# One opening block with eight banks, and the second attention's context made behind the scan

**Profile.** The page is one execution under the profiler, slowest core; times in us unless marked ns, Lnnn a source line. Parts: engine busy times, 40 slices in busy tenths (PEclk is TensorE's granted clock), DMA queues, the critical chain, the costliest instruction groups (busy, mean ns, idle before and its releaser), DMA issues.

```text
span 708.9 us, 18437 instructions
## 1 busy us (share of the span) xinstructions
PE 565.3 (80%) x6129; PEld 461.8 (65%) x6144; DVE 481.4 (68%) x1350; ACT 435.4 (61%) x913; POOL 362.3 (51%) x646
## 2 busy tenths in 40 slices
PE   3796999998997715999849999996987873399990
PEld 1485778776775615999735776764665652299990
DVE  6653468888687452555458999985899986155554
ACT  1453278886684323888526767665786852388872
POOL 5711434665488573566535434321454867355661
PEclk9997569998798756999959999999899997599995
DMA  7749980000000012222190000000000001122216
GB/s 199 223 152 336 337 281 1 2 3 2 9 16 25 24 41 54 77 70 72 38 366 22 2 2 2 2 2 1 2 3 10 25 24 41 51 75 72 72 44 189
DMA packets 42169, 52.66 MB, mean 74 GB/s; under 512 B 11277, under 2 KB 37213, under 8 KB 41789
## 3 DMA queue, kind: packets, MB, share of 16 engines
q1 hardware_dynamic: 33277, 40.04, 18.0%
q0 software_dynamic: 4544, 9.35, 4.0%
q10 hardware_dynamic: 4256, 2.10, 1.0%
HBM read 41.04 MB, written 28.22 MB: 98 GB/s over the span
## 4 chain that ended last, share of the span: by engine, by line
PE 22%; POOL 17%; issue 14%; DVE 13%; DMA 3%; ACT 2%; SPq 0%; POOLq 0%; ACTq 0%; DVEq 0%
POOL yo L1592 10%; PE p_pT L1432 6%; PE p_s L1418 3%; PE p_o L1458 3%; POOL xs L1131 3%; PE p_o L1463 3%; DVE x_prob L1177 3%; DVE x_inv L1184 2%; POOL to_row L1587 2%; DVE x_top L1167 2%; PE p_s L1409 2%; DMA back<-yo 1%; PE p_s L1700 1%; ACT x_pT L1325 1%; DMA xs<-send,x_index 1%
## 5 line engine op out<-in xcount | busy, mean ns | idle before, releaser
L1592 POOL DMA_INDIRECT yo<-context,to_row x78 | 76.0, 975 | 65.6 <-POOL to_row L1587 51.4
L1654 ACT ACTIVATE context<-pack 128x1156 f32 x78 | 90.6, 1166 | 26.5 <-DVE context L1626 17.6
L1700 PE MATMUL p_s<-xT_f,context 128*128 128x128 f32 x624 | 85.8, 282 | 0.0
L1700 PEld LDWEIGHTS p_s<-xT_f,context 128*128 128x128 f32 x624 | 79.3, 199 | 0.0
L1131 POOL DMA_INDIRECT xs<-send,x_index x64 | 64.1, 1001 | 22.1 <-issue 15.9
L1619 DVE TENSOR_SCALAR context<-p_s,context 128x128 f32<-128x128 f32 x156 | 47.5, 346 | 34.1 <-PE p_s L1700 34.1
L1325 ACT ACTIVATE x_pT<-p_pT 128x512 f32<-128x512 f32 (+1 forms) x96 | 48.8, 524 | 28.4 <-PE p_pT L1432 26.1
L1661 ACT ACTIVATE context<-p_s,context 128x128 f32<-128x128 f32 x156 | 47.6, 355 | 21.6 <-PE p_s L1700 12.0
L1432 PE MATMUL p_pT<-sq,x_prob 128*128 128x128 f32 x320 | 54.4, 297 | 6.3 <-ACT x_pT L1325 5.5
L1167 DVE TENSOR_REDUCE x_top<-p_s 128x12 f32<-128x924 f32 (+2 forms) x48 | 46.9, 1006 | 15.9 <-PE p_s L1418 15.8
L1177 DVE TENSOR_TENSOR x_prob<-p_s,x_top 128x768 f32<-128x768 f32 (+2 forms) x96 | 50.0, 576 | 0.1
(11 more groups left out here) (257 smaller groups left out, 1498.6 us busy)
## 6 DMA issues: line engine op xcount, KB each, us to landing
xs<-in_blank SPq DMA_DIRECT2D x2, 8707.5 KB, 42.8
pack<-in_pack SPq DMA_DIRECT2D x16, 578.0 KB, 9.2
context<-xs SPq DMA_DIRECT2D x78, 64.5 KB, 1.8
back<-yo SPq DMA_DIRECT2D x6, 256.0 KB, 4.7
back<-yo ACTq DMA_DIRECT2D x6, 256.0 KB, 5.6
yo<-context,to_row POOLq DMA_INDIRECT x78, 2.3
x<-in_x SPq DMA_DIRECT2D x4, 256.0 KB, 4.4
xs<-send,x_index POOLq DMA_INDIRECT x64, 2.4
```

Source lines behind the costliest of these rows:

```text
L1592: nc.gpsimd.indirect_dma_start(yo[:, :], bass.IndirectOffsetOnAxis(to_row[:, n % NY, :], 0), y[:, n % NY, :], None).then_inc(y_stored[n % ...
L1654: nc.scalar.activation(ws[:, n % NW, :], pack[:, bass.ds(e, 1), :].rearrange("p a w -> p (a w)"), ACT.Copy).then_inc(ws_ready, 1)
L1700: ins = mm(p_h[n % 2][k // 2][:, P * (k % 2):P * (k % 2 + 1)], ws[:, n % NW, P * k:P * (k + 1)], xT[:, n % 2, :], start=True, stop=True)
```

**Starting point.**

- time, median of 3 runs: 710.86 us (709.66 to 713.04)
- the profiled execution, its own time: 711.03 us
- its span in the trace: 708.9 us
- mean granted TensorE clock: 0.877
- TensorE (PE) busy: 565.3 us, 80%
- VectorE (DVE) busy: 481.4 us, 68%
- ScalarE (ACT) busy: 435.4 us, 61%
- GpSimd (POOL) busy: 362.3 us, 51%
- chain that ended last: PE 22%, POOL 17%, issue 14%, DVE 13% of the span

**Reference program.**

```python
def _L0_attn_ref(in_seq, t_k, t_v, t_q, W1, b1, W2, b2):   # the scan
    def step(params, x):
        z, y = x @ t_k.T, x @ t_v.T
        grads = jax.grad(loss_fn)(params, z, y)            # of mean((recon(z) - y)**2)
        new_params = p - LR * g
        return new_params, _recon(new_params, x @ t_q.T)   # recon(z) = z + gelu(z@W1.T+b1)@W2.T + b2

def _L0_xattn_ref(x, context, mask, Wq, Wk, Wv, Wo, bo, g1, b1, g2, b2):
    xn, cn = _layer_norm(x, g1, b1), _layer_norm(context, g2, b2)
    q, k, v = xn @ Wq.T, cn @ Wk.T, cn @ Wv.T              # 16 heads of 8
    return softmax(where(mask, q k / sqrt(8), -inf)) v @ Wo.T + bo

x = x + _L0_attn_ref(_layernorm(x), ...)
x = x + _L0_xattn_ref(_layernorm(x), ctx_1024, mask_BxS2_bf1, ...)
x = x + _L0_ffn_ref(_layernorm(x), ...)                    # top 2 of 8 experts, 128 -> 512 -> 128
x = x + _L1_attn_ref(_layernorm(x), ...)                   # self attention with ALiBi
x = x + _L1_xattn_ref(_layernorm(x), ctx_1024, ctx_1024, mask_BxS2_ik0, ...)   # k, v from the context as it is
x = x + _L1_ffn_ref(_layernorm(x), ...)                    # again top 2 of 8
```

**Change tried.** The opening becomes one block with eight banks: two each for the turned x and for the turned query, one each for the other four products; the context's products reuse them. VectorE subtracts tk and tv inside the loop over x and casts the identity late, and it adds each query group between context statistics. Only attention 0's context is made there. Attention 1's (`second_context`) reads the transposed context from where the keys will lie, and its four groups run in the main block: ScalarE's copies in rounds 18 to 20, TensorE's groups 0 and 1 in rounds 21 and 23 and the others after the count, VectorE's group 0 in round 21 and the others after the routing table. GpSimd's writes that the scan needs stand in the opening. The DMAs that place the masks and blank the scatter buffer are issued from the main block. The "last" tile holds the last 16 keys instead of 13 keys and zeros, and the probabilities are stored to match.

```diff
-CONTEXT_LOADS = 6
+CONTEXT_LOADS = 4
...
-    "out"), (0, "e_"), (0, "dh"), (4, "tp2"), (8, "rank"), (2, "project"), ...
+    "out"), (0, "e_"), (0, "dh"), (4, "tp2"), ({0: 21, 1: 23}, "c1"), (8, "rank"), (2, "project"), ...
-    "da"), (8, "address"), (3, "shift"), (1, "count"), (0, "w1n"), (5, "rcount"), (0, "b1n"), (0, "w2Tn"))
+    "da"), (8, "address"), (3, "shift"), (1, "count"), (0, "w1n"), (5, "rcount"), (0, "b1n"), (0, "w2Tn"), ({0: 21}, "c1"))
-    "c_rturn"), (3, "exp"), (7, "c_rlg"))
+    "c_rturn"), (3, "exp"), (7, "c_rlg"), ({0: 18, 1: 19, 2: 20, 3: 20}, "c1"))
...
             @block.sync
             def _(sp):
+                sp.wait_ge(m["masks_made"], MASK_STEPS)
+                ...                              # 16 loads that place the masks, 2 that blank xs, as before
                 f0["sync"](sp)
...
             @block.gpsimd
             def _(pool):
                 pool.wait_ge(m["loaded_rest"], 16 * m["n_rest"])
-                for n in ("hT", "hqT"):
-                    nc.gpsimd.memset(m["scan_work"][n], 0.0).then_inc(m["scan_sems"]["set_up"], 1)
-                pool.wait_ge(m["scan_sems"]["set_up"], 2)
-                pool.wait_ge(m["masks_placed"], 64 * NG)
                 nc.gpsimd.memset(m["x_work"]["prob"][:, :, NH * KM:], 0.0).then_inc(m["x_sems"]["set_up"], 1)
                 nc.gpsimd.tensor_copy(m["send"][:, :, :, 0], m["token"][:, :, :]).then_inc(m["x_sems"]["set_up"], 1)
                 pool.wait_ge(m["x_sems"]["set_up"], 2)
-                for n, tile in enumerate((m["scan_work"]["hT"][HID:HID + 1, :], ...)):
-                    nc.gpsimd.memset(tile, 1.0).then_inc(m["scan_sems"]["set_up"], 1)
-                    pool.wait_ge(m["scan_sems"]["set_up"], n + 3)
...
                 x0["table"](dve)
+                for g in range(1, NB // 4):
+                    c1["vector"](dve)(g, g % 2)
                 f0["vector"](dve)
...
                 x0["count"](pe)
+                for g in range(2, NB // 4):
+                    c1["tensor"](pe)(g, g % 2)
+                pe.wait_ge(m["c1"]["read"], 3 * (NB // 4))
                 f0["tensor"](pe)
...
+            p_x = [ps(f"p_x{u}", pctx) for u in range(2)]
+            p_zT, p_qT, p_e0T, p_z = (ps(f"p_{n}", pctx) for n in ("zT", "qT", "e0T", "z"))
+            p_q = [ps(f"p_q{u}", pctx) for u in range(2)]
+            p_k, p_v, p_r = p_zT, [p_qT, p_e0T], [p_z, p_q[0]]
...
+                @block.vector
+                def _(dve):
+                    ...
+                    for g in groups:
+                        dve.wait_ge(loaded_x[g], 16)
+                        count(dve, *of_x, g)
+                        if g:
+                            norm_x(g - 1)
+                        if g == 1:
+                            dve.wait_ge(loaded_squares, 16)
+                            nc.vector.tensor_tensor(tkv[:, :], m["w"]("tk"), m["w"]("tv"), ALU.subtract).then_inc(tkv_ready, 1)
+                    norm_x(groups[-1])
+                    dve.wait_ge(loaded_c, 16)
+                    for g in groups:
+                        count(dve, *of_c, g)
+                        if g:
+                            norm_c(g - 1)
+                        dve.wait_ge(q_ready, g + 1)
+                        nc.vector.tensor_tensor(flat(x, g), p_q[g % 2][:, :], flat(x, g), ALU.add).then_inc(q_added, 1)
+                    norm_c(groups[-1])
+                    dve.wait_ge(m["loaded_context"], 16 * CONTEXT_LOADS)
+                    dve.wait_ge(v_zero, 1)
+                    for g in groups:
+                        dve.wait_ge(v_ready, g + 1)
+                        keep_values(nc, m, 0, g, p_v[g % 2], p_r[g % 2], v_kept)
+                        if g == 0:
+                            nc.vector.tensor_copy(m["ident_bf"][:, :], eye).then_inc(tkv_ready, 1)
...
+def second_context(nc, m):
+    GS, s = 4, m["c1"]
+    p_v, p_r, p_k = [m["p_s"][:, 2 * u, :] for u in range(2)], [m["p_s"][:, 2 * u + 1, :] for u in range(2)], m["p_pT"][:, 1, :]
+    keysT = m["ctx_k"][1]
+    def tensor(pe):
+        def products(g, u):
+            if g == 0:
+                pe.wait_ge(m["x_sems"]["shifted"], 4 * NB)
+                for n, count in (("w1_new", NB), ("b1_new", 2 * NB), ("w2T_new", NB)):
+                    pe.wait_ge(m["scan_sems"][n], count)
+            wait(pe, s["read"], 3 * (g - 1))
+            pe.wait_ge(s["spread"], 2 * (g + 1))
+            values(p_v[u], p_r[u], mm, m["spread"][0][:, g], m["spread"][1][:, g], m["w"]("x1_v")).then_inc(s["v"], 1)
+            wait(pe, s["read"], 3 * g)
+            mm(p_k[:, 0:GS * TC], m["w"]("x1_k"), flat(g), start=True, stop=True).then_inc(s["k"], 1)
+    def scalar(act):
+        def copies(g, u):
+            if g == 0:
+                act.wait_ge(m["scan_sems"]["aq"], NB)
+                act.wait_ge(m["scan_sems"]["eT_sb"], NB)
+            for to, keys in spread(m["spread"][0][:, g], m["spread"][1][:, g], keysT, g):
+                nc.scalar.activation(to, keys, ACT.Copy).then_inc(s["spread"], 1)
+    def vector(dve):
+        def keep(g, u):
+            dve.wait_ge(s["v"], g + 1)
+            keep_values(nc, m, 1, g, p_v[u], p_r[u], s["read"])
+            dve.wait_ge(s["k"], g + 1)
+            nc.vector.tensor_scalar(flat(g), p_k[:, 0:GS * TC], m["col"]("x1_bk"), None, ALU.add).then_inc(s["read"], 1)
...
+def values(p_v, p_r, mm, first, last, wv):
+    for j in range(4):
+        of = slice(P * j, P * (j + 1))
+        mm(p_v[:, of], first[:, j, :], wv, start=True, stop=True)
+        ins = mm(p_r[:, of], last[:, j, :], wv, start=True, stop=True)
+    return ins
...
-        return prob[:, p, at_:at_ + NH * width].rearrange("p (h k) -> p h k", k=width)[:, :, 0:k1 - k0]
+        return prob[:, p, at_:at_ + NH * width].rearrange("p (h k) -> p h k", k=width)[:, :, width - (k1 - k0):]
```

More of the change, by code:

```diff
@@ L181, in build @@
         cols = sb("cols", [P, len(COLS)])
-        ones = sb("ones", [P, P])
+        ones = sb("ones", [P, 1])
         ones_bf = sb("ones_bf", [P, P], BF16)
@@ L233, in build @@
         m["countdown"] = sb("countdown", [P, NE])
+        m["mk_0"] = sb("mk_0", [NB, TC], BF16)
+        m["mk_1"] = sb("mk_1", [NB, 3, TC], BF16)
+        room_v = sb("room_v", [P, 2 * NH * STRIP])
+        m["v_s1"] = carve(room_v)(2, NH, STRIP)
+        m["scan_work"] = scan_work(carve(room_v))
+        m["scan_sems"] = {n: sem("t_" + n) for n in SCAN_SEMS}
+        m["masks_made"] = sem("masks_made")
+        m["c1"] = {n: sem("c1_" + n) for n in ("k", "v", "read", "spread")}
         loaded_scan = sem("loaded_scan")
@@ L252, in build @@
         m["prob_s1"] = carve(own_scores)(2, NH * P)
+        m["spread"] = [part(NB // 4, 4, P) for part in (carve(own_scores), carve(own_scores[:, NH * P:]))]
         for room, names in ((back, ("z", "zT")), (own_scores, ("qT", "e0T"))):
@@ L292, in _ @@
             def _(sp):
+                sp.wait_ge(m["masks_made"], MASK_STEPS)
+                for g in range(NG):
+                    r0 = STRIP * g
+                    sp.dma_start(m["mask_0"][r0:r0 + 1, :, :].rearrange("a b k -> a (b k)"), m["mk_0"][:, :]).then_inc(m["masks_placed"], 16)
+                    for r in range(3):
+                        sp.dma_start(m["mask_1"][r0 + r:r0 + r + 1, :, :].rearrange("a b k -> a (b k)"),
+                                     m["mk_1"][:, r, :]).then_inc(m["masks_placed"], 16)
+                for q in range(2):
+                    sp.dma_start(m["xs"][q].rearrange("(a r) d -> a (r d)", a=P), t["blank"].rearrange("(a r) d -> a (r d)", a=P)).then_inc(m["blanked"][q], 16)
                 f0["sync"](sp)
@@ L315, in _ @@
                 f0["gpsimd"](pool)
+                pool.wait_ge(m["c1"]["read"], 3 * (NB // 4))
                 staggered(s1["gpsimd"](pool) + later(x1["gpsimd"](pool)))
@@ L393, in prelude @@
             sem(n) for n in ("c_counted", "c_centred", "c_rstd_ready", "c_normed"))
-        c_turned, cT_sb, k_ready, k_sb, v0_ready, v0_sb, v1_ready, v1_sb = (
-            sem(n) for n in ("c_turned", "c_cT_sb", "c_k", "c_k_sb", "c_v0", "c_v0_sb", "c_v1", "c_v1_sb"))
+        c_turned, cT_sb, c_spread, k_ready, k_sb, v_ready, v_kept = (
+            sem(n) for n in ("c_turned", "c_cT_sb", "c_spread", "c_k", "c_k_sb", "c_v", "c_v_kept"))
         with ExitStack() as pctx:
@@ L405, in prelude @@
             cnT = csb("cnT", [P, NB, TC])
-            ctxT = csb("ctxT", [P, NB, TC])
-            first = csb("first", [P, 3, GS, P])
-            last = csb("last", [P, 3, GS, P])
+            firsts, lasts = csb("firsts", [P, 2, GS, P]), csb("lasts", [P, 2, GS, P])
             mk_u8 = pctx.enter_context(nc.sbuf_tensor("mk_u8", [NB, TC], U8))
@@ L414, in prelude, with count @@
             mk_f = csb("mk_f", [NB, TC])
-            mk_0 = pctx.enter_context(nc.sbuf_tensor("mk_0", [NB, TC], BF16))
-            mk_1 = pctx.enter_context(nc.sbuf_tensor("mk_1", [NB, 3, TC], BF16))
             groups = range(NB // GS)
[L419 to L433, removed]
```

(53 more changed lines are left out.)

416 lines of the change are left out of this document (171 added, 245 removed).

**Effect.** The kernel now needs 2.6% less time.

The changed kernel takes 690.31 us (median of 4 runs, 688.26 to 694.62) against 710.26 us (median of 4) for the kernel before. The ratio is 0.9736, with a 95% interval from 0.9692 to 0.9779: 20 us faster by the medians. Ratios and their intervals leave out runs more than 1.5% above the fastest one of the same kernel. I had forecast 695.3 us with a range of 690.5 to 699.5; the median lies 0.2 us under its low end.

The account below looks back on a forecast made before the run. The scan waits for two serial opening blocks, the first mostly TensorE waits, the second TensorE-bound. Savings of 6, 8.5 and 1.8 us, with 0.5 charged for ScalarE's copies, sum to about 16: 695.3 us expected, range 690.5 to 699.5.

Parts of the forecast that it names:

- The forecast of the mechanism: Opening: two blocks in series, and the scan waits for both; savings there were to total about 16 us.
- the first part of the opening: Opening's first block, where TensorE is mostly kept waiting: cast and add return 6.0 us, 6 counted in all.
- double banks help little more: Opening's first part: doubled banks for turned input and query add little to the 6.0 us from cast and add.
- The cast's 3.67 us: Opening's first block: TensorE waits 3.67 us for the identity cast, which the change takes out of the way.
- The sums: Opening's first block: residual add queued behind context statistics costs TensorE 2.29 us; query sums placed between statistics remove it.
- The context part: Opening's second block, bound by TensorE: only one attention's context stays, 12.5 of 21.4 us, about 8.5 us saved.
- The memsets: Before the scan: GpSimd's memsets move ahead of the barrier, saving 1.8 us.
- Hiding the second context: Behind the scan: second attention's context fits TensorE's idle gaps, with 0.5 us charged for ScalarE's copies.
- two groups before each ranking: Before each ranking step: two context groups of about 2.5 us of TensorE fit, two into the long gap.
- The low side of the range: Whole kernel: 690.5 us would come from a TensorE clock that stays high into the scan.
- The strongest way to a slower kernel: Ranking and scatters: unhidden moved groups delay them some 18 us, giving 713 us; chance of slower 0.02.

Follow-up runs that it names:

- the last experiments: Changed kernel with Gelu's table loaded in the opening: 690.94 us; also with the last context products kept behind the barrier: 689.02 against 690.82 us.

**Why the prediction was right in direction and 5 us short.**

**What made the kernel faster.** The scan's first matmul starts at 42.25 us instead of 63.13, 20.88 us earlier, and the spans differ by 20.4 us. The scan is a serial chain that waits for the whole opening, and everything behind it moves with it: from the scan's first matmul to the end it is 645.8 us before and 646.3 after. The forecast of the mechanism, that microseconds of the opening count one to one, held. The runs show it to within some microseconds only: another execution of the changed kernel took 642.2 us over the same stretch, and a run with one more small instruction in the opening 650.2.

**The step that failed: the first part of the opening, put at 6 us, measured 10.05.** I had added up the two waits that the profile named, 3.67 us for VectorE's identity cast and 2.29 us for a residual sum queued behind context statistics, and took the rest of the part to cost the same as before. The rest shrank by 4.1 us. Up to the first query transposes the part became 5.57 us shorter (15.98 instead of 21.55 us), and from there to the last ones 4.48 us (11.23 instead of 15.71). In the first piece, beside the wait, TensorE's work from the product with tk-tv to the first query transposes took 1.46 us instead of 2.73, since before it ran at a granted clock of 0.50 behind the wait. The second piece holds what the sum of named waits had no term for. The timeline of the kernel before, query transposes and the turning of the next group:

```profile
21.55 0.86 PE L579 MATMUL p_q<-sq,own_scores 128*128 128x128 f32 x4
22.93 0.66 PE L554 MATMUL p_x<-sq,xn 128*128 128x128 f32 x4 [0.53 <-ACT xnT L537]
...
26.44 0.60 PE L579 MATMUL p_q<-sq,own_scores 128*128 128x128 f32 x4
27.83 0.65 PE L554 MATMUL p_x<-sq,xn 128*128 128x128 f32 x4 [0.79 <-ACT xnT L537]
```

A group took 4.89 us here, where no late sum was in the way, and takes 3.89 in the changed kernel with no idle time. The change had also moved TensorE's turning of the next group of x from ahead of a group's products to between them, and ScalarE's copy of it from first to third place. With that order put back in the changed kernel (and one bank for turned x, which alone cost nothing) groups took 4.91 us, and the last query transposes started 4.07 us later, 3.1 of them behind the first ones. That double banks help little more was right: with single banks in the new order the query part stayed at 11.23 us to the hundredth.

How the 10.05 us divide stays open in part. Put back one at a time, the order costs 4.07 us, the early cast 3.41 and the late sums 0.64; early cast, late sums and single banks together, in the new order, cost 9.25. The steps cover each other's waits, and the gains of single ones don't add up.

**The cast's 3.67 us were not the cast's own.** It took 3.41 us before, while GpSimd cleared the value tiles, and 0.21 us with its old place and no clearing beside it; TensorE then waited 1.6 us. The change moved the cast and the clearing, and I had priced the first alone. That the sum came to about the named 3.67 us again (3.41 for the early cast put back) is luck: it is made of 1.6 us of waiting and of slower matmuls behind it, the product with tk-tv with 2.07 us instead of 1.18.

**The sums were worth less by themselves.** With only the order of sums and statistics put back, the query part grew by 0.64 us, since two query banks cover it; with single banks, old order of sums and early cast together the wait was 3.38 us. Banks and order are two cures for one wait.

**The context part, forecast at 8.5 us, measured 9.13**, and for the reason given: TensorE's busy time in it fell from 20.54 to 11.71 us, its idle time only from 2.52 to 2.23. With the second attention's context put back into the one-block opening, the part took 23.16 us, as the old one did (23.06), and the kernel took 699.86 us. One block and the extra banks brought nothing net there; four groups of 2.3 us taken out brought it all. Two errors of the forecast offset each other: it set 12.5 us for the new part, which took 13.94, against an old part of 21.4, which by the same events was 23.06. (And 21.4 less 12.5 is 8.9, not 8.5.)

**The memsets: 1.8 us forecast, 1.70 measured**, from the last kept product to the scan's first matmul.

**Hiding the second context: 0.5 us forecast, 0.5 measured, by luck at that size.** Of the 0.5 us, 0.35 fell between the scan's start and the ranking. That stretch took 188.69 us before, 189.04 in the changed kernel, 184.91 in another execution of the changed kernel, and 189.16 with the second context's work, ScalarE's copies too, left out; so the 0.35 can't be put down to the copies. One pair of them is seen to delay a copy of turned probabilities by 0.2 to 0.3 us against its matmul (1.33 us behind its start, 1.01 in the old kernel, 1.13 without the work), and no run shows more. What the runs do show is that nothing large is lost: with all that work left out the kernel took 692.43 us, no less than with it. The ranking behind the second group of products came 1 us later, and the scatters didn't notice: from the ranking before it to the end of the last scatter it took 16.68 us in the old kernel, 16.70 in the changed one and 16.69 without the work. (The forecast also spoke of two groups before each ranking; by its own 2.5 us a group and 3.31 us of idle time there is room for one, and one is what the change puts there.)

**The low side of the range came another way.** I had tied it to a TensorE clock that stays high into the scan. The granted clock was 0.50 for the first 30 us of the scan in both kernels; the time went low since the opening gave more.

**The strongest way to a slower kernel**, that the moved groups delay ranking and scatters by 18 us, was far off. Even with all four groups behind the routing table, the worst place tried, the first expert transpose came only 0.5 us later against the last scatter than in the changed kernel.

**What to carry to other kernels.**

Price a reordered stage by its period, not by its largest waits alone: compare the time of one group in the old trace with what the busiest engine must do in it (here 4.89 us against 3.89), since small waits, of 0.53 and 0.79 us here, add up from group to group. Where an instruction that others wait for lasts long, look at what other engines do beside it before giving its place the blame. Look for idle time of an engine beside a serial queue of another (here GpSimd's scatters) as the place for work that blocks a serial chain at its start. Two remedies for the same wait, such as a second bank and another order, should be tried one by one: here either was nearly enough for the query sums, and for turned x the second bank did nothing.

**What the runs showed of the hardware that I hadn't expected.**

VectorE's cast of the 128x128 identity lasted until GpSimd's clearing of a 128x4096 tile beside it had ended. It took 0.21 or 0.22 us in the four runs where no clearing overlapped it. In the kernel before it took 3.41 us and ended at 18.77, the first of the two clearings at 18.69; in the changed kernel, where it is off the path, 1.98 us, ending at 35.41, the clearing at 35.33; with the old order of turning x 0.84 us, ending at 38.35, the clearing at 38.26.

TensorE's granted clock was 0.50, its lower level of 1.2 GHz, for the scan's first rounds, from 42.5 us to past 75 us in the changed kernel, although the windows show TensorE busy for 92 to 100% of most five-microsecond stretches there. Those rounds are short dependent matmuls, many of 32 columns. The windows of the changed kernel:

```profile
50.00:55.00 5.00, 4.61 (x22) 3.61 (x23) 2.52 (x15) 1.04 (x6) 1.84 (x6) 0.50 0.63 204
55.00:60.00 5.00, 5.00 (x22) 3.96 (x20) 2.01 (x10) 2.37 (x9) 2.74 (x7) 0.50 1.09 396
60.00:65.00 5.00, 4.82 (x24) 2.95 (x23) 1.98 (x9) 0.24 (x1) 1.61 (x3) 0.50 0.86 272
...
80.00:90.00 10.00, 9.77 (x138) 7.92 (x141) 8.65 (x28) 8.97 (x19) 3.42 (x8) 1.00 1.05 348
```

The busy share of matmuls is modelled and at half clock every one lasts longer, so a full-looking window is no sign of a full clock.

The clock also differs between executions of the same kernel, and the time with it: the changed kernel took 684.52 us at a mean clock of 0.899 and 692.83 at 0.886. That is more than the 1 to 3 us which the last experiments moved, and so those are shown only between events of the traces. What decides where the clock falls in a given execution stays open.
